# A Mamba layer on one core: the sum over states by accumulating transposes, with the gate applied to tokens on partitions

## The chip, the core and the metric

The kernel runs on one core of a Trainium2 chip. Its engines are TensorE (PE, matrix products; its weight loads are listed apart as PEld), VectorE (DVE), ScalarE (ACT), GpSimd (POOL) and SyncE (SP), which here only issues DMAs. Each engine works through its own instructions in the order of the program; between engines only semaphores order the work. The metric is the time of one execution on the device in microseconds (us).

## The reference, cut to what matters

Four layers run one after the other on 32 sequences of 256 tokens and 128 features in float32: linear attention, a feed-forward layer, a Mamba layer, and the feed-forward layer again. The change touches the Mamba layer alone:

```python
xz = x @ W_in                      # 128 -> 512
xc, z = jnp.split(xz, 2, axis=-1)  # 256 inner channels each
xc = silu(conv(xc))                # causal, 4 taps, one filter per channel
B_ssm = (xc @ W_xproj)[..., 16:]   # 16 states
delta = softplus(xc @ W_dt + b_dt)
deltaA = exp(delta[..., None] * -exp(A_log))
dx = delta * xc
# per token t:
s = dA_t * s + dx_t[:, :, None] * B_t[:, None, :]
y = einsum('bdn,bn->bd', s, B_t) + Dp * x_t
out = (y * silu(z)) @ W_out
```

The reference of the whole kernel also normalises each layer's input and adds its output to x, as the code below does.

## The kernel before, in words

x stays in SBUF as `x_res`. The Mamba layer works through 16 units (`u`) of 512 tokens, that is two sequences. The 256 inner channels are two halves (`h`) of 128, which lie on the partitions; tokens lie along the free axis. The 16 states are taken two at a time, so a unit has 16 steps `k`: steps 0 to 7 are half 0, steps 8 to 15 half 1. One step is

- `exps`: ACT writes the decay exp(delta·A) of two states into a PSUM buffer (two buffers);
- `drive`: dx·B of two states into one of 8 SBUF state buffers, on POOL for steps 0, 4, 7, 8 and 15, on DVE for the other eleven; DVE reads dx from the PSUM tile `ps_dx`, where ACT puts it (`copy_dx`), and for half 1 its first drive is that of step 9;
- `scan`: DVE runs the recurrence over 1024 elements;
- `read`: POOL multiplies the scanned states by B, in place;
- `reduce`: PE adds the two states into the PSUM tile `ps_y`, with the identity as weights and 512 tokens streaming. The first reduce of a half is preceded by the product with diag(Dp), which starts the sum.

When a half is summed, DVE gates it (`take_y`: `ps_y` times silu(z)) into `y_gated`; PE may start the next half in `ps_y` only then. `project_out` multiplies both gated halves by W_out into `bank_b`, and `add_out` on DVE adds them to x.

Two more PSUM tiles, `bank_a` (the profile calls it `mamba_ps_t`) and `bank_b`, carry everything else of the next units in turn: the transposed input of unit u+2, its z, its convolution, then for unit u+1 B and the two products for delta. The order of all of this is written by hand as loops over `k`, one per engine. A slot `k` of PE sums step `k-2` and then does one piece of the other work. A slot of ACT computes the decay of step `k+1` and then its other pieces; a slot of DVE issues the drive of step `k+2` and then the scan of step `k`; a slot of POOL issues a drive of step `k+4`, if it has one, and then the read of step `k`. `over_units` runs this body for every unit with the first two and the last two unrolled. Every slot is in order: where ACT waits for PE, the decays behind wait too.

## Time and profile before

| | us |
|---|---|
| median of three runs | 1309.82 |
| the three runs | 1308.39, 1310.59, 1309.82 |
| the profiled execution's own time | 1311.65 |
| its span, first to last instruction | 1309.9 |
| its mean granted TensorE clock | 0.955 of full speed |

The stages lie one after the other in the span: attention to about 260, the first feed-forward layer to 332, the Mamba layer to 1239, the second feed-forward layer to the end. The Mamba layer is nearly 70% of the time. In the page's 40 slices (33 us each) it is slices 11 to 38:

```profile
PE   5899999779688898988889889888888988987688
DVE  4999999879289999999999999999999999899788
ACT  3544444377575756757566575765756657554295
POOL 5888878688189999999999999999999999999796
PEclk9999999979889998989989999998998999989989
```

Each digit is the busy share of a slice in tenths; PEclk is the granted TensorE clock in tenths of full speed. DVE and POOL stand at 9 throughout the Mamba layer, PE at 8 or 9 with its clock now and then below full, ACT between 5 and 7.

### The profile page before, as it was taken

Reading aid. Unit: us, or ns where it says so; the run is one execution under the profiler, and the core shown is the slowest. Engines: PE = TensorE matmul, PEld = TensorE weight load, DVE = VectorE, ACT = ScalarE, POOL = GpSimd, SP = SyncE. Lnnn points to the kernel's source line nnn. Section 1 sums busy time; section 2 is a strip of 40 time slices with the busy share of each in tenths; the row PEclk is TensorE's granted clock in tenths of the full one; section 3 lists DMA queues with packets and bytes.
Section 4 is the critical chain, followed back from the end, with each engine's and each line's share of the span. In section 5 each row is a group of like instructions: output and inputs, shape, how many; then the busy total and the mean of one; then the engine's idle time right before and its main releaser. Section 6 shows DMA issues by size and latency. Waiting matters only on the chain. (4 is left out here: it accounts for less than half of the span.)

```text
span 1309.9 us, 14848 instructions
## 1 busy us (share of the span) xinstructions
PE 1121.7 (86%) x3680; PEld 592.4 (45%) x3680; DVE 1178.5 (90%) x1467; ACT 772.7 (59%) x1365; POOL 1151.3 (88%) x819
## 2 busy tenths in 40 slices
PE   5899999779688898988889889888888988987688
PEld 3676666657233343343333334334333333432366
DVE  4999999879289999999999999999999999899788
ACT  3544444377575756757566575765756657554295
POOL 5888878688189999999999999999999999999796
PEclk9999999979889998989989999998998999989989
DMA  5000000000040303113031130311303113030002
GB/s 179 1 1 0 0 0 0 1 1 2 33 188 39 129 0 130 77 54 130 1 129 77 54 129 0 129 69 62 130 0 129 74 56 129 1 129 0 1 33 97
DMA packets 14816, 78.37 MB, mean 60 GB/s; under 512 B 2848, under 2 KB 3616, under 8 KB 6432
## 3 DMA queue, kind: packets, MB, share of 16 engines
q1 hardware_dynamic: 14752, 77.70, 14.9%
q14 instruction: 47, 0.39, 0.1%
q8 instruction: 17, 0.28, 0.1%
HBM read 72.98 MB, written 4.72 MB: 59 GB/s over the span
## 5 line engine op out<-in xcount | busy, mean ns | idle before, releaser
L870 POOL TENSOR_TENSOR mamba_states<-mamba_states,mamba_b_all 128x1024 f32<-128x1024 f32 x256 | 597.9, 2362 | 31.8 <-DVE mamba_states L923 31.8
L923 DVE TENSOR_TENSOR_SCAN mamba_states<-mamba_decay,mamba_states 128x1024 f32<-128x1024 f32 x256 | 577.2, 2275 | 17.9 <-ACT mamba_decay L1149 17.9
L970 PE MATMUL mamba_ps_y<-mamba_states,ident 128*128 128x512 f32 x1024 | 498.6, 617 | 40.4 <-POOL mamba_states L870 40.3
L1149 ACT ACTIVATE mamba_decay<-mamba_delta,mamba_a_neg 128x510 f32<-128x510 f32 x512 | 331.1, 680 | 201.8 <-DVE mamba_states L923 199.4
L970 PEld LDWEIGHTS mamba_ps_y<-mamba_states,ident 128*128 128x128 f32 x1024 | 193.4, 196 | 304.9 <-issue 213.5
L913 DVE TENSOR_TENSOR mamba_states<-mamba_ps_dx,mamba_b_all 128x1024 f32<-128x1024 f32 x176 | 211.8, 1204 | 11.3 <-ACT mamba_ps_dx L1140 10.9
L864 POOL TENSOR_TENSOR mamba_states<-mamba_dx,mamba_b_all 128x1024 f32<-128x1024 f32 x80 | 188.9, 2361 | 0.2
L625 PE MATMUL att_ps_sum<-att_kv,att_triangle 128*128 128x288 f32 x512 | 142.5, 411 | 18.1 <-POOL att_kv L495 17.3
L495 POOL TENSOR_TENSOR att_kv<-att_qk,att_v_one 128x1152 f32<-128x1152 f32 x64 | 137.8, 2174 | 8.9 <-DVE att_qk L538 7.6
L625 PEld LDWEIGHTS att_ps_sum<-att_kv,att_triangle 128*128 128x128 f32 x512 | 91.6, 191 | 49.7 <-POOL att_kv L495 21.7
L970 PE MATMUL mamba_ps_y<-mamba_xc,mamba_d_diag 128*128 128x512 f32 x64 | 45.4, 798 | 70.4 <-DVE mamba_y_gated L931 70.4
L556 DVE TENSOR_REDUCE att_num_den<-att_prod 128x144 f32<-128x1152 f32 x64 | 91.0, 1422 | 12.4 <-ACT att_prod L719 11.2
L547 DVE TENSOR_TENSOR att_prod<-att_ps_sum,att_qk 128x576 f32<-128x576 f32 x128 | 94.3, 737 | 5.7 <-PE att_ps_sum L625 5.6
L377 ACT ACTIVATE ffn_xn<-x_res,ffn_shift,ffn_rstd 128x128 f32<-128x128 f32 x128 | 52.7, 483 | 29.9 <-POOL ffn_shift L247 29.9
L970 PE MATMUL mamba_bank_b<-mamba_xt,mamba_w_tap 128*128 128x512 f32 x128 | 59.8, 591 | 0.0
L970 PE MATMUL mamba_ps_t<-mamba_xt,mamba_w_tap 128*128 128x512 f32 x128 | 57.9, 594 | 0.0
L857 POOL TENSOR_TENSOR mamba_dx<-mamba_delta,mamba_xc 128x1024 f32<-128x1024 f32 x16 | 37.6, 2348 | 21.9 <-DVE mamba_delta L905 21.9
L158 ACT ACTIVATE att_xn<-x_res,att_shift,att_rstd 128x128 f32 (+1 forms) x64 | 26.3, 482 | 49.7 <-POOL att_shift L149 49.7
L510 POOL TENSOR_TENSOR att_att<-att_num_den,att_inv_den 128x256 f32<-128x256 f32 x32 | 20.2, 632 | 40.0 <-DVE att_inv_den L562 40.0
L970 PEld LDWEIGHTS mamba_ps_y<-mamba_xc,mamba_d_diag 128*128 128x128 f32 x64 | 11.6, 226 | 96.6 <-DVE mamba_y_gated L931 96.1
L613 PE MATMUL att_ps_qkv<-w_qkv,att_xt 128*128 128x384 f32 x128 | 49.4, 511 | 3.1 <-DVE att_qk L538 2.4
L1096 ACT COPY mamba_xt<-mamba_ps_t 128x512 f32<-128x512 f32 x16 | 9.4, 587 | 69.5 <-PE mamba_ps_t L167 69.5
(125 smaller groups left out, 1536.3 us busy)
## 6 DMA issues: line engine op xcount, KB each, us to landing
mamba_b_all<-b_rows SPq DMA_DIRECT2D x64, 1024.0 KB, 7.6
out_x<-x_res SPq DMA_DIRECT2D x16, 256.0 KB, 2.0
x_res<-in_x SPq DMA_DIRECT2D x1, 3584.0 KB, 13.2
x_res<-in_x SPq DMA_DIRECT2D x1, 512.0 KB, 3.6
...
```

The costliest lines, as they stand in the source:

```text
L377: op = nc.scalar.activation(xn[:, u % 2, j * P:(j + 1) * P], unit(u, j * P, (j + 1) * P), ACT.Identity, bias=shift[:, u % NR, j:j + 1], sc ...
L495: nc.gpsimd.tensor_tensor(kv[:, s, t], k.broadcast_to([P, H, HE, HD]), v.broadcast_to([P, H, HE, HD]), ALU.mult).then_inc(kv_ready, 1)
L547: nc.vector.tensor_tensor(out, sums, q.unsqueeze(3).broadcast_to([P, NBK, HB, HE, HD]), ALU.mult).then_inc(prod_ready, 1)
L556: nc.vector.tensor_reduce(num_den[:, t], prod[:, t, :, :, 0:HD + t], AX_X, ALU.add).then_inc(reduced, 1)
L613: op = nc.tensor.matmul(ps_qkv[:, t, 0:3 * D], xt[:, par, j * P:(j + 1) * P], w_qkv[:], start=True, stop=True)
L625: op = nc.tensor.matmul(ps_sum[:, n % 2, b, 0:BC], triangle[:], kv[:, s, t, h:h + HB].rearrange("p h e d -> p (h e d)"), start=True, stop= ...
L864: nc.gpsimd.tensor_tensor(states[:, k % NSC], dx[:, ph % 2, h, :].unsqueeze(1).broadcast_to([P, GS, UC]), b_all[:, ph % 2, GS * j:GS * (j ...
L870: nc.gpsimd.tensor_tensor(states[:, k % NSC], states[:, k % NSC], b_all[:, ph % 2, GS * j:GS * (j + 1), :], ALU.mult).then_inc(read_out, 1)
L913: nc.vector.tensor_tensor(states[:, k % NSC], ps_dx[:].unsqueeze(1).broadcast_to([P, GS, UC]), b_all[:, ph % 2, GS * j:GS * (j + 1), :], A ...
L923: nc.vector.tensor_tensor_scan(flat, decay[:, k % ND].rearrange("p n s t -> p (n s t)"), flat, 0.0, ALU.mult, ALU.add).then_inc(scanned, 1)
L970: return nc.tensor.matmul(out, lhsT, rhs, start=start, stop=stop)
L1149: op = nc.scalar.activation(decay[:, k % ND, g, :, 1:SEQ], seqs(delta[:, ph % 2, h, :])[:, :, 1:SEQ], ACT.Exp, scale=a_neg[:, h, n:n + 1])
```

## The change

The sum over states now ends with tokens on the partitions. `reduce` no longer streams 512 tokens over identity weights twice a step; it loads 128 columns of a state as weights, streams the identity over them in transpose mode, and lets the transposes add up in `ps_y`: 8 transposes of 128x128 a step where two products of 128x512 stood. The diag(Dp) product has its operands swapped and is cut into four pieces, and so is z (`z_matrix`), so that z is laid out as the sum is. `take_y` is the same DVE instruction on the new layout. W_out needs channels on the partitions again, so PE transposes each gated half (`turn_y`, four transposes into `bank_b` for half 0 and `bank_a` for half 1), ACT copies it to SBUF (`copy_y`), and `project_out` reads that copy. The second z product and its copy each move to a later slot. `y_gated` has one buffer instead of two.

```diff
--- before.py
+++ after.py
@@ -803,7 +803,8 @@
         delta = m.sb("delta", [P, 2, DI, UC])
         dx = m.sb("dx", [P, 2, DI, UC])
         states = m.sb("states", [P, NSC, GS, UC])
-        y_gated = m.sb("y_gated", [P, 2, DI, UC])
+        y_gated = m.sb("y_gated", [P, DI, UC])
+        y_t = m.sb("y_t", [P, DI, UC])
 
         zeros_ready, decay_zeroed = m.sem("zeros_ready"), m.sem("decay_zeroed")
         a_exp_ready, a_ready = m.sem("a_exp_ready"), m.sem("a_ready")
...
@@ -927,8 +929,8 @@
 
                 dve.wait_ge(reduced, u * NI + (h + 1) * NJ)
                 dve.wait_ge(gate_ready, u + 1)
-                after(dve, out_ready, u - 1)
-                nc.vector.tensor_tensor(y_gated[:, ph % 2, h, :], ps_y[:], z_gate[:, ph, h, :],
+                after(dve, y_turned, DI * (u - 1) + h + 1)
+                nc.vector.tensor_tensor(y_gated[:, h, :], ps_y[:], z_gate[:, ph, h, :],
                                         ALU.mult).then_inc(y_taken, 1)
 
             def add_out(u):
@@ -977,9 +979,12 @@
                 bank, sem = ((bank_a, z0_ready), (bank_b, z1_ready))[h]
                 pe.wait_ge(xt_ready, u + 1)
                 if h == 1:
-                    after(pe, x_ready, u - 2)
-                mm(seqs(bank[:]), w_in[:, (DI + h) * P:(DI + h + 1) * P], xt[:, :, TAPS - 1:TAPS - 1 + SEQ],
-                   True, True).then_inc(sem, 1)
+                    after(pe, y_copied, DI * (u - 2) + 1)
+                for j in range(TU):
+                    t0 = TAPS - 1 + j * P % SEQ
+                    op = mm(bank[:, j * P:(j + 1) * P], xt[:, j * P // SEQ, t0:t0 + P],
+                            w_in[:, (DI + h) * P:(DI + h + 1) * P], True, True)
+                op.then_inc(sem, 1)
 
             def conv(u, h, taps=range(TAPS)):
 
@@ -1004,6 +1009,7 @@
                     pe.wait_ge(xc_ready, u + 1)
                 else:
                     pe.wait_ge(b_t_ready, u + 1)
+                    after(pe, y_copied, DI * (u - 1))
                 for i in range(DI):
                     op = mm(bank[:], w_dt[:, i, h * P:(h + 1) * P], xc[:, ph % 2, i, :], i == 0, i == DI - 1)
                 op.then_inc(sem, 1)
@@ -1012,18 +1018,36 @@
                 h, j = divmod(k, NJ)
                 if j == 0:
                     after(pe, y_taken, DI * u + h)
-                    mm(ps_y[:], d_diag[:, h, :], xc[:, ph % 2, h, :], True, False)
+                    for t in range(TU):
+                        nc.tensor.matmul(ps_y[:, t * P:(t + 1) * P], xc[:, ph % 2, h, t * P:(t + 1) * P],
+                                         d_diag[:, h, :], start=t == 0, stop=False, skip_group_check=True)
                 pe.wait_ge(read_out, u * NI + k + 1)
                 for g in range(GS):
-                    op = mm(ps_y[:], consts["ident"][:], states[:, k % NSC, g, :], False, j == NJ - 1 and g == GS - 1)
+                    for t in range(TU):
+                        op = nc.tensor.matmul(ps_y[:, t * P:(t + 1) * P], states[:, k % NSC, g, t * P:(t + 1) * P],
+                                              consts["ident"][:], start=False, stop=j == NJ - 1 and g == GS - 1,
+                                              is_transpose=True, skip_group_check=True)
                 op.then_inc(reduced, 1)
 
-            def project_out(u, ph, last):
-                pe.wait_ge(y_taken, DI * (u + 1))
+            def turn_y(u, h, last=False):
+
+                bank = (bank_b, bank_a)[h]
+                pe.wait_ge(y_taken, DI * u + h + 1)
+                if h == 0:
+                    after(pe, x_ready, u)
+                elif not last:
+                    pe.wait_ge(b_t_ready, u + 3)
+                for t in range(TU):
+                    op = nc.tensor.transpose(bank[:, t * P:(t + 1) * P], y_gated[:, h, t * P:(t + 1) * P],
+                                             consts["ident"][:])
+                op.then_inc(y_turned, 1)
+
+            def project_out(u, last):
+                pe.wait_ge(y_copied, DI * (u + 1))
                 pe.wait_ge(delta_ready, DI * NU if last else DI * (u + 2) + 1)
                 for j in range(TU):
                     for h in range(DI):
-                        op = mm(bank_b[:, j * P:(j + 1) * P], y_gated[:, ph % 2, h, j * P:(j + 1) * P], w_out[:, h, :],
+                        op = mm(bank_b[:, j * P:(j + 1) * P], y_t[:, h, j * P:(j + 1) * P], w_out[:, h, :],
                                 h == 0, h == DI - 1)
                 op.then_inc(out_ready, 1)
 
@@ -1056,15 +1080,19 @@
                         b_matrix(u + 1, (ph + 1) % 4)
                     if k == 4 and not last:
                         dt_matrix(u + 1, (ph + 1) % 4, 0)
+                    if k == 5 and not first:
+                        turn_y(u - 1, 1, last)
                     if k == 6 and not last:
                         dt_matrix(u + 1, (ph + 1) % 4, 1)
                     if k == 8 and not first:
-                        project_out(u - 1, (ph + 3) % 4, last)
+                        project_out(u - 1, last)
                     if k == 10 and is_unit(u + 2):
                         transpose(u + 2)
                     if k == 11 and is_unit(u + 2):
                         z_matrix(u + 2, 0)
-                    if k == 12 and is_unit(u + 2):
+                    if k == 12:
+                        turn_y(u, 0)
+                    if k == 13 and is_unit(u + 2):
                         z_matrix(u + 2, 1)
                     if k == 14 and is_unit(u + 2):
                         conv(u + 2, 0)
@@ -1074,8 +1102,8 @@
             over_units(pe, body, 4)
             for k in range(NI - LAG, NI):
                 reduce(NU - 1, (NU - 1) % 4, k)
-            pe.wait_ge(x_ready, NU - 1)
-            project_out(NU - 1, (NU - 1) % 4, True)
+            turn_y(NU - 1, 1, True)
+            project_out(NU - 1, True)
 
         @block.scalar
         def _(act):
@@ -1138,6 +1166,12 @@
                 act.wait_ge(dx_ready, u + 1)
                 after(act, dve_driven, u * NVD + h * FIRST_HALF)
                 nc.scalar.copy(ps_dx[:], dx[:, ph % 2, h, :]).then_inc(dx_copied, 1)
+
+            def copy_y(u, h):
+                bank = (bank_b, bank_a)[h]
+                act.wait_ge(y_turned, DI * u + h + 1)
+                after(act, out_ready, u)
+                nc.scalar.copy(y_t[:, h, :], bank[:]).then_inc(y_copied, 1)
 
             def exps(u, ph, k):
                 h, j = divmod(k, NJ)
@@ -1173,6 +1207,10 @@
                         exps(u + 1, (ph + 1) % 4, 0)
                     if k == 2 and not last:
                         silu(u + 1, (ph + 1) % 4)
+                    if k == 5 and not first:
+                        copy_y(u - 1, 1)
+                    if k == 12:
+                        copy_y(u, 0)
                     if k == 5:
                         copy_dx(u, ph, 1)
                     if k == 9 and is_unit(u + 2):
@@ -1181,7 +1219,7 @@
                         copy_xt(u + 2)
                     if k == 12 and is_unit(u + 2):
                         copy_z(u + 2, (ph + 2) % 4, 0)
-                    if k == 13 and is_unit(u + 2):
+                    if k == 14 and is_unit(u + 2):
                         copy_z(u + 2, (ph + 2) % 4, 1)
                     if last:
                         continue
@@ -1195,6 +1233,7 @@
                         copy_dx(u + 1, (ph + 1) % 4, 0)
 
             over_units(act, body, 4)
+            copy_y(NU - 1, 1)
```

How the order moves, in three places. First PE, in slots 10 to 15 of a unit, from the first sum of half 1 on (`mamba_ps_t` is bank_a, `mamba_xn` the normalised input; `w_in` and `mamba_xt` make z, `w_tap` the convolution). Before:

```order
L970 MATMUL mamba_ps_y<-mamba_xc,mamba_d_diag 128x512
L970 MATMUL mamba_ps_y<-mamba_states,ident 128x512 x2
L167 MATMUL mamba_ps_t<-ident,mamba_xn 128x128 x4
L970 MATMUL mamba_ps_y<-mamba_states,ident 128x512 x2
L970 MATMUL mamba_ps_t<-mamba_xt,w_in 128x512
L970 MATMUL mamba_ps_y<-mamba_states,ident 128x512 x2
L970 MATMUL mamba_bank_b<-mamba_xt,w_in 128x512
```

The same place now:

```order
L1022 MATMUL mamba_ps_y<-mamba_d_diag,mamba_xc 128x128 x4
L1027 MATMUL mamba_ps_y<-ident,mamba_states 128x128 x8
L167 MATMUL mamba_ps_t<-ident,mamba_xn 128x128 x4
L1027 MATMUL mamba_ps_y<-ident,mamba_states 128x128 x8
L972 MATMUL mamba_ps_t<-w_in,mamba_xt 128x128 x4
L1027 MATMUL mamba_ps_y<-ident,mamba_states 128x128 x8
L1041 MATMUL mamba_bank_b<-ident,mamba_y_gated 128x128 x4
L1027 MATMUL mamba_ps_y<-ident,mamba_states 128x128 x8
L972 MATMUL mamba_bank_b<-w_in,mamba_xt 128x128 x4
```

The transposes of the gated half 0 stand behind the sum of step 10, and the second z behind the sum of step 11, one step later than before.

Second ACT, slots 11 to 14 of a unit (`mamba_decay` are the decays, two rows a step; `mamba_z_gate` the copies of z). Before:

```order
L1096 COPY mamba_xt<-mamba_ps_t 128x2x256
L1149 ACTIVATE mamba_decay<-mamba_delta,mamba_a_neg 128x2x255 x2
L1102 COPY mamba_z_gate<-mamba_ps_t 128x512
L1149 ACTIVATE mamba_decay<-mamba_delta,mamba_a_neg 128x2x255 x2
L1102 COPY mamba_z_gate<-mamba_bank_b 128x512
L1149 ACTIVATE mamba_decay<-mamba_delta,mamba_a_neg 128x2x255 x2
```

Now (the last row is the copy of dx for the next unit's half 0, which before stood right behind the last decays above):

```order
L1124 COPY mamba_xt<-mamba_ps_t 128x2x256
L1183 ACTIVATE mamba_decay<-mamba_delta,mamba_a_neg 128x2x255 x2
L1174 COPY mamba_y_t<-mamba_bank_b 128x512
L1130 COPY mamba_z_gate<-mamba_ps_t 128x512
L1183 ACTIVATE mamba_decay<-mamba_delta,mamba_a_neg 128x2x255 x4
L1130 COPY mamba_z_gate<-mamba_bank_b 128x512
L1168 COPY mamba_ps_dx<-mamba_dx 128x512
```

A copy that waits for PE now stands ahead of the first copy of z, and the second copy of z stands between the decays of step 15 and the copy of dx.

Third PE in slots 3 to 8 of a unit, now (`w_b` makes B, `w_dt` the two products for delta, `w_out` the output):

```order
L972 MATMUL mamba_ps_t<-mamba_xc,w_b 16x512 x2
L1027 MATMUL mamba_ps_y<-ident,mamba_states 128x128 x8
L972 MATMUL mamba_bank_b<-mamba_xc,w_dt 128x512 x2
L1027 MATMUL mamba_ps_y<-ident,mamba_states 128x128 x8
L1041 MATMUL mamba_ps_t<-ident,mamba_y_gated 128x128 x4
L1027 MATMUL mamba_ps_y<-ident,mamba_states 128x128 x8
L972 MATMUL mamba_ps_t<-mamba_xc,w_dt 128x512 x2
```

Before, it read the same without the fifth row and with 128x512 products in place of the sums. The fifth row, the turn of half 1 of the unit before, stands behind the sum of step 3 of this unit; on ACT its copy stands in slot 5, ahead of the copy of dx for half 1.

## Rows read from the trace of the kernel before

**Rows 1.** Page, part 1: busy time, share of the span, instructions.

```profile
PE 1121.7 (86%) x3680; PEld 592.4 (45%) x3680; DVE 1178.5 (90%) x1467; ACT 772.7 (59%) x1365; POOL 1151.3 (88%) x819
```

**Rows 2.** Windows, 13 units: us, busy PE PEld DVE ACT POOL, clock, DMA share, GB/s.

```profile
457.10:1167.20 710.10, 626.00 (x1560) 271.79 (x1560) 672.45 (x526) 450.70 (x712) 681.08 (x335) 0.96 0.19 78
```

**Rows 3.** Groups by line on PE: shapes, count, busy, mean ns, idle before.

```profile
L970 PE MATMUL mamba_ps_y<-mamba_states,ident 128*128 128x512 f32 x1024 | 498.6, 617 | 40.4 <-POOL mamba_states L870 40.3
L970 PE MATMUL mamba_bank_b<-w_out,mamba_y_gated 128*128 128x128 f32 x256 | 31.2, 275 | 0.8 <-issue 0.8
```

**Rows 4.** Timeline of PE, two units and the layer's start: start, us, instruction, idle before.

```profile
338.48 1.11 PE L167 MATMUL mamba_ps_t<-ident,mamba_xn 128*128 128x128 f32 x4 [7.40 <-ACT mamba_xn L158]
...
567.83 2.08 PE L970 MATMUL mamba_ps_y<-mamba_xc,mamba_d_diag 128*128 128x512 f32 x2 [3.47 <-DVE mamba_y_gated L931]
569.69 3.62 PE L970 MATMUL mamba_ps_y<-mamba_states,ident 128*128 128x512 f32 x4
...
622.65 1.13 PE L970 MATMUL mamba_ps_y<-mamba_xc,mamba_d_diag 128*128 128x512 f32 x2 [3.49 <-DVE mamba_y_gated L931]
623.62 1.88 PE L970 MATMUL mamba_ps_y<-mamba_states,ident 128*128 128x512 f32 x4
625.33 0.60 PE L167 MATMUL mamba_ps_t<-ident,mamba_xn 128*128 128x128 f32 x4
```

**Rows 5.** Windows after the first half is gated, in two units.

```profile
567.80:573.10 5.30, 5.27 (x6) 2.09 (x7) 5.30 (x4) 0.12 (x1) 5.30 (x3) 0.50 0.00 0
...
622.60:626.00 3.40, 3.35 (x11) 1.83 (x12) 3.40 (x4) 0.18 (x2) 3.40 (x2) 1.00 0.01 2
```

**Rows 6.** Timeline of DVE in the same units and the one behind.

```profile
575.71 2.29 DVE L923 TENSOR_TENSOR_SCAN mamba_states<-mamba_decay,mamba_states 128x1024 f32<-128x1024 f32 x1 [1.30 <-ACT mamba_decay L1149]
578.34 2.29 DVE L923 TENSOR_TENSOR_SCAN mamba_states<-mamba_decay,mamba_states 128x1024 f32<-128x1024 f32 x1 [0.34 <-ACT mamba_decay L1149]
581.52 1.23 DVE L913 TENSOR_TENSOR mamba_states<-mamba_ps_dx,mamba_b_all 128x1024 f32<-128x1024 f32 x1 [0.89 <-ACT mamba_ps_dx L1140]
...
606.89 1.20 DVE L913 TENSOR_TENSOR mamba_states<-mamba_ps_dx,mamba_b_all 128x1024 f32<-128x1024 f32 x1
...
621.34 0.66 DVE L936 TENSOR_TENSOR x_res<-mamba_bank_b,x_res 128x512 f32 x1
...
649.53 0.69 DVE L931 TENSOR_TENSOR mamba_y_gated<-mamba_ps_y,mamba_z_gate 128x512 f32<-128x512 f32 x1 [2.44 <-PE mamba_ps_y L970]
```

**Rows 7.** Timeline of POOL: reads of steps 3, 10 and the next 3.

```profile
601.50 2.35 POOL L870 TENSOR_TENSOR mamba_states<-mamba_states,mamba_b_all 128x1024 f32<-128x1024 f32 x1
...
621.50 2.37 POOL L870 TENSOR_TENSOR mamba_states<-mamba_states,mamba_b_all 128x1024 f32<-128x1024 f32 x1 [1.43 <-DVE mamba_states L923]
...
655.63 2.35 POOL L870 TENSOR_TENSOR mamba_states<-mamba_states,mamba_b_all 128x1024 f32<-128x1024 f32 x1
```

**Rows 8.** Timeline of ACT: copies of dx, the decays behind, delta's softplus, second z.

```profile
580.73 0.57 ACT L1140 COPY mamba_ps_dx<-mamba_dx 128x512 f32<-128x512 f32 x1
581.24 1.30 ACT L1149 ACTIVATE mamba_decay<-mamba_delta,mamba_a_neg 128x510 f32<-128x510 f32 x2
...
603.89 0.57 ACT L1140 COPY mamba_ps_dx<-mamba_dx 128x512 f32<-128x512 f32 x1
...
606.07 0.67 ACT L1130 ACTIVATE mamba_dt_ln1p<-mamba_bank_b,b_dt 128x512 f32<-128x512 f32 x1
...
608.01 0.63 ACT L1135 ACTIVATE mamba_dt_ln1p<-mamba_dt_ln1p 128x512 f32<-128x512 f32 x1
...
631.18 0.59 ACT L1102 COPY mamba_z_gate<-mamba_bank_b 128x512 f32<-128x512 f32 x1 [0.60 <-PE mamba_bank_b L970]
```

**Rows 9.** Timeline of DVE, the end of the Mamba layer.

```profile
1235.86 0.69 DVE L931 TENSOR_TENSOR mamba_y_gated<-mamba_ps_y,mamba_z_gate 128x512 f32<-128x512 f32 x1 [5.68 <-PE mamba_ps_y L970]
...
1238.71 0.69 DVE L936 TENSOR_TENSOR x_res<-mamba_bank_b,x_res 128x512 f32<-128x512 f32 x1 [2.16 <-PE mamba_bank_b L970]
```

5 lines of the change are left out of this document (3 added, 2 removed).

## The prediction

> **What bounds the kernel now.** I read the page's busy times first: DVE and POOL lead, PE is close behind, ACT has room [rows 1]. The page's chain of waits covers only the last layer, so I went on by stages. The window over 13 whole units of the Mamba layer lasts 710.1 us, 54.62 us a unit, with DVE busy 672.45, POOL 681.08 and PE 626.0 [rows 2]. So a unit costs DVE 51.73 us and POOL 52.39 us of work, and each idles between 2 and 3 us of it. Only this idle time can be won, since the change leaves DVE's and POOL's instructions as they are: 54.62 - 52.39 = 2.2 us a unit at the very most.
>
> What is this idle time? DVE's timeline shows two kinds of unit, about in turn. In the one, the clock of PE falls while PE waits 3.47 us for `take_y`; PE then takes to 573.1 over one diag product and one sum [rows 4], at a clock of 0.50 [rows 5]. ACT's copies of x and z wait for PE, the decays wait behind them in order, and DVE waits 1.30 + 0.34 + 0.89 = 2.53 us [rows 6]. In the other the clock holds at 1.00 over the same place [rows 5], but at the next `take_y` PE is late with the half's last sums, and DVE waits 2.44 us [rows 6]. POOL waits for DVE at its read of step 10, 1.43 us here [rows 7]. PE is thus the cause of nearly all idle time that counts, though it is not the busiest engine.
>
> **What the change costs and saves, part by part.** The sum over states: a pass of a 128x512 product takes 0.43 us from start to start (four passes from 623.62 to 625.33 [rows 4]), and a product is two passes, so a step's two products cost 1.72 us. A 128x128 transpose is one pass: the four at 625.33 last 0.60 us with a tail, so they stream at 0.11 us each [rows 4], and the 128x128 products of the output, 275 ns each alone, overlap to 31.2 / 256 = 0.12 us [rows 3]. Eight transposes are 0.88 us: 0.84 us less a step, 13.4 us less PE time a unit. That a transpose adds into PSUM is not in the trace; its price lies between 0.11 us and the 0.24 us that each takes at the low clock (four in 1.11 us [rows 4]). I take 0.11, the row of the same shape at full clock; at 0.24 nothing would be saved. The diag product and z in four pieces cost the same as in one (8 passes of 0.11 for 2 of 0.43). New are 8 transposes a unit on PE, 0.9 us, and two copies on ACT of 0.57 us each, as the copies of dx take [rows 8]. `take_y` stays one DVE instruction of 0.69 us.
>
> What this removes: PE's late last sums (2.44 us) go. Between the second convolution parts PE saves 0.84 us on each of five sums, 4.2 us, more than the wait.
>
> What it adds is in ACT's order. At half 0, ACT now waits for the turn of y ahead of the copy of z, and the second copy of z stands between the decays of step 15 and the copy of dx, where DVE waits. At full clock, counted from PE's start after `take_y`: diag 0.89, sum 0.88, transposes 0.44, the copy of x, sum, z product, sum and turn: y is copied at 5.4 to 5.9, and the decays of step 14 are just in time. The second z comes behind the sum of step 11, and its copy (0.5 us from start to start) delays dx: DVE waits about 0.6 us. If the clock is low at the start, it costs more. PE now gets to this wait earlier, idle about 6 us where it was 3.5 us, so I expect the clock to be low here in most units. If it rises 5.3 us after PE's start, as in the unit at 567.8 [rows 5], the decays of step 14 come 1.7 us late, and dx 0.2: 1.9 us. If it rises at 3.4 or 6.8 us, 1.1 or 2.9 us.
>
> At half 1 it adds a loop that wasn't there. The turn stands behind the sum of step 3, which waits for POOL's read of step 3; its copy stands ahead of the copy of dx, for which DVE's drive of step 9 waits. From the end of that read to the drive: hand-over 0.1, eight transposes and four with their tail 1.48, hand-over 0.05, copy 0.5 to the next start, copy of dx 0.57, hand-over 0.2: 2.9 us. In the unit shown the read ends at 603.85 [rows 7] and the drive starts at 606.89 [rows 6]: 3.04 us. It fits by 0.1 us only, where the copy of dx at 603.89 [rows 8] had 2.4 us to spare. From that drive to the end of the scan of step 10 DVE needs 621.34 - 606.89 = 14.45 us [rows 6], POOL takes it up 0.16 us later, and from there to the end of its next read of step 3 it needs 657.98 - 621.50 = 36.48 us [rows 7]. Behind the late copy of dx stand the decays of step 7 (start 0.51 us later, 1.23 us) and the softplus of delta, 2.57 us (606.07 to 608.64) [rows 8]; DVE would want delta 0.35 us sooner. The loop: 2.9 + 14.45 + 0.16 + 36.48 + 0.35 = 54.3 us. DVE's own round is 51.73 + 0.35 + 1.9 = 54.0 us, or 53.2 to 55.0 us with the clock's 1.1 to 2.9.
>
> So the idle time moves from one cause to another. With the units changing between the two rounds I take 54.5 us for 54.62. From the first gate to the last body that is 14 units: -1.7 us. At the end of the layer the last sum comes 0.8 us sooner, but turn, copy and hand-overs (0.6 + 0.6 + 0.2) stand between the last `take_y` and the product, where DVE waits 2.16 us now [rows 9]: +0.6 us. The start has no cover to lose. Sum: 1311.65 - 1.7 + 0.6 = 1310.5 us for the profiled execution, which lay 1.8 us above the median of the runs, so 1309 us.
>
> **The rivals.** *The clock stays low past half 0.* Slower. With PE's work a quarter smaller (48.2 - 13.4 + 0.9 = 35.7 us a unit), long idle stretches and only short pieces of work between, the clock may not come back before the long convolution of slot 14. For it: in 567.8 to 573.1 PE was busy 5.27 of 5.30 us before it came back [rows 5], and now it would wait for ACT and POOL within as much time. Against: in attention, with many short products and waits, the page's slices have it at nine tenths or more all along. The price, all at half clock: diag 1.72, sum 1.76, transposes 0.88 (4.4); sum 6.2, z 7.9, sum 9.7, turn with tail 10.8; copies of y and z to 11.9, decays of step 14 at 13.2, where DVE wants them at 8.7: 4.5 us, and 0.2 for dx. A unit is 51.73 + 4.7 + 0.35 = 56.8 us, 2.2 us more, 31 us over 14: 1341 us. It decides from a rise later than about 6 us after the start.
>
> The row shows PE idle or lightly loaded, then 0.50 [rows 4, 5]. The Trainium skill (TensorE: Matmul & The Clock Gate, Part 4: PE-mode transpose) says that transposes do not count as busy for the clock as products do. By it the transposes, now most of PE's instructions, would keep the clock low, and this rival's time would hold; no run here shows it yet, for all transposes of the kernel before stand in fours among products.
>
> *The loops do not bind.* Faster. If hand-overs are shorter and POOL runs further ahead than in the unit at 603.85, what is left is POOL's 52.39 and about 0.6 of waiting: 53.0 us, 1.6 us less, 23 us over 14 units: 1288 us. For it: the loop binds by tenths of a microsecond. Against: POOL, being busier than DVE, can only fall back when DVE's stalls go, and that tightens the loop.
>
> *The transposes don't save.* If an adding transpose costs up to 0.24 us, PE is as loaded as before, and the twelve transposes in the loop of half 1 cost 0.13 us more each: 54.3 + 1.6 = 55.9 us a unit, 1328 us. It is the change not doing what it says.
>
> **How the numbers follow.** Stalls exchanged: 0.47, at 1309 us, its own range 1303 to 1317 (54.1 to 55.1 us a unit). Clock low: 0.28, at 1341 us, and more if half 1 catches it too, up to 1365 us. Loops slack: 0.18, at 1288 us. Dear transposes: 0.07, at 1328 us. The range 1293 to 1345 leaves out the best part of the third case and the worst of the second. Under 0.2%, 2.6 us, a measurement of this kernel cannot tell a change. The first case gives 0.17 to faster, 0.17 to no change and 0.13 to slower; with the others: faster 0.35, same 0.17, slower 0.48.
>
> **What would show it.** Sums of about 0.9 us a step and a busy PE some 13 us less a unit show the saving; no wait of DVE for `ps_y` but the last shows the removed stall. A wait of DVE's drive for `ps_dx` at step 9, tied to the end of POOL's read of step 3, shows the loop. Waits of ACT's copy of y for PE, then of DVE's scan for the decay of step 14, with the clock at 0.50, show the clock's part; their length tells the first case from the second. A unit of 53 us with DVE and POOL both over 98% busy would prove the forecast wrong on the one side, a unit over 56 us on the other.

## The result, and the profile after

| | before | after |
|---|---|---|
| median of 8 runs each, us | 1310.45 (1308.39 to 1311.39) | 1315.12 (1311.63 to 1315.65) |
| profiled execution, us | 1311.65 | 1315.51 |
| its span, us | 1309.9 | 1313.8 |
| mean granted TensorE clock | 0.955 | 0.914 |

The change makes the kernel slower by a third of a per cent: ratio 1.0033, with the interval 1.0024 to 1.0042. I had forecast 1309 us, slightly faster. The time lies inside the range of 1293 to 1345, on the other side of no change.

First the page's busy times and three of its groups: out<-in, shapes, count, then busy us, mean ns, idle time before and what ended it. They answer to [rows 1, 3].

```profile
PE 962.9 (73%) x5216; PEld 716.7 (55%) x5216; DVE 1182.9 (90%) x1467; ACT 784.0 (60%) x1397; POOL 1151.5 (88%) x819
...
L925 DVE TENSOR_TENSOR_SCAN mamba_states<-mamba_decay,mamba_states 128x1024 f32<-128x1024 f32 x256 | 578.2, 2277 | 24.5 <-ACT mamba_decay L1183 23.4
...
L1027 PE MATMUL mamba_ps_y<-ident,mamba_states 128*128 128x128 f32 x2048 | 295.1, 294 | 138.5 <-POOL mamba_states L872 138.5
L915 DVE TENSOR_TENSOR mamba_states<-mamba_ps_dx,mamba_b_all 128x1024 f32<-128x1024 f32 x176 | 212.3, 1207 | 12.1 <-ACT mamba_ps_dx L1168 11.2
```

PE is busy 158.8 us less. Its sums fall from 498.6 us to 295.1, 0.79 us a step with the low clock's share in both. DVE and POOL do what they did. So the saving is real, and it lands on an engine that was already waiting: PE now idles 138.5 us for POOL's reads, against 40.4.

The window over 13 whole units, as in [rows 2], and two stretches after half 0 is gated in one of them (columns: us, busy of PE, PEld, DVE, ACT, POOL, granted clock, DMA share, GB/s):

```profile
459.10:1165.70 706.60, 489.83 (x2808) 363.42 (x2808) 676.46 (x526) 459.26 (x738) 681.27 (x335) 0.92 0.20 79
676.90:681.50 4.60, 4.57 (x21) 4.58 (x22) 4.60 (x4) 0.12 (x1) 4.60 (x3) 0.50 0.02 4
681.50:685.00 3.50, 3.25 (x29) 3.02 (x27) 3.50 (x2) 2.00 (x4) 3.50 (x2) 0.98 0.00 0
```

706.60 us for 13 units is 54.35 us each, where 54.62 stood. PE has 37.7 us of work in each, 10.5 less than before. The units are thus a little faster, and yet the kernel is slower. Going from one `take_y` of half 0 to the next in DVE's timeline shows how. Before, the units took 54.2 or 54.8 to 55.0 us, about in turn, and the last 49.1. Now they take 54.8, then 54.3 each, except for two of 55.6; the 14th takes 52.6 and the last 51.9. By stages of the span:

| stage | before | after | difference |
|---|---|---|---|
| start to second layer's first instruction (same code) | 265.7 | 267.1 | +1.4 |
| from there to the first `take_y` | 136.6 | 137.2 | +0.6 |
| first `take_y` to that of the last unit but one (14 units) | 764.9 | 761.4 | -3.5 |
| from there to the last unit's first `take_y` | 49.1 | 51.9 | +2.8 |
| to the last `take_y` | 19.5 | 18.6 | -0.9 |
| last `take_y` to the next layer's first transpose | 9.1 | 12.6 | +3.5 |

The sum is +3.9 us, the difference of the spans; the layer behind takes 65.0 us in both. The first row can't be the change's: no instruction there differs, and over the 14 profiled executions of this study the point lies between 264.36 and 267.07 us. Nor is the second shown to be: the changed kernel and its variants, which share their code up to there, take 136.3 to 137.2 us for it, and the kernel as changed happens to be at the upper end of both.

**A steady unit.** The loop of half 1, in the timelines of POOL, PE, ACT and DVE (start, us, engine, line, instruction, idle before and what ended it):

```profile
709.95 2.35 POOL L872 TENSOR_TENSOR mamba_states<-mamba_states,mamba_b_all 128x1024 f32<-128x1024 f32 x1
712.35 1.09 PE L1027 MATMUL mamba_ps_y<-ident,mamba_states 128*128 128x128 f32 x8 [1.02 <-POOL mamba_states L872]
713.28 0.60 PE L1041 MATMUL mamba_ps_t<-ident,mamba_y_gated 128*128 128x128 f32 x4
713.91 0.59 ACT L1174 COPY mamba_y_t<-mamba_ps_t 128x512 f32<-128x512 f32 x1 [1.66 <-PE mamba_ps_t L1041]
714.40 0.59 ACT L1168 COPY mamba_ps_dx<-mamba_dx 128x512 f32<-128x512 f32 x1
715.20 1.20 DVE L915 TENSOR_TENSOR mamba_states<-mamba_ps_dx,mamba_b_all 128x1024 f32<-128x1024 f32 x1
...
730.08 2.36 POOL L872 TENSOR_TENSOR mamba_states<-mamba_states,mamba_b_all 128x1024 f32<-128x1024 f32 x1 [1.56 <-DVE mamba_states L925]
```

POOL's read of step 3 ends at 712.30 and DVE's drive starts at 715.20: 2.90 us, with sum, turn and two copies between. POOL's next wait for DVE ends at 730.08, 14.88 us behind the drive. With the 36.48 us of [rows 7] that makes 54.26 us, the length of ten of the fourteen units. Here DVE shows no wait at the drive, only 0.39 us ahead of the three scans: they end at 715.28, just when dx is there. In ten of the fourteen units it waits 0.15 to 1.22 us for dx at this place. The row alone does not say which round holds the unit, DVE's own or this loop; experiments 1, 2 and 4 do.

**The last unit and the layer's end**, in the timelines of ACT, DVE and PE:

```profile
1202.52 0.59 ACT L1174 COPY mamba_y_t<-mamba_ps_t 128x512 f32<-128x512 f32 x1 [4.47 <-PE mamba_ps_t L1041]
1203.62 1.22 DVE L915 TENSOR_TENSOR mamba_states<-mamba_ps_dx,mamba_b_all 128x1024 f32<-128x1024 f32 x1 [2.55 <-ACT mamba_ps_dx L1168]
...
1236.96 1.11 PE L1041 MATMUL mamba_ps_t<-ident,mamba_y_gated 128*128 128x128 f32 x4 [0.79 <-DVE mamba_y_gated L933]
1238.75 3.79 PE L972 MATMUL mamba_bank_b<-w_out,mamba_y_t 128*128 128x128 f32 x16 [0.68 <-ACT mamba_y_t L1174]
1242.57 0.69 DVE L938 TENSOR_TENSOR x_res<-mamba_bank_b,x_res 128x512 f32<-128x512 f32 x1 [5.67 <-PE mamba_bank_b L972]
```

The unit that ends at the last unit's gate had no waits at all before: DVE and POOL are both busy for 49.14 of 49.14 us in the first of these windows of the kernel before.

```profile
1167.18:1216.32 49.14, 38.73 (x84) 15.29 (x84) 49.14 (x32) 21.78 (x35) 49.14 (x22) 0.90 0.00 1
1230.00:1239.00 9.00, 7.20 (x27) 3.40 (x25) 1.16 (x3) 0.00 (x0) 3.78 (x2) 1.00 0.00 0
```

No later unit is prepared there and DVE has less to do, but POOL's read still releases PE, and the copy of dx still stands behind the copy of y. Now DVE waits 2.55 us. At the end, the turn and the output product run at half clock: four transposes in 1.11 us and the product in 3.79, and DVE waits 5.67 us where it waited 2.16 [rows 9] at full clock (second window). This low clock is no fixed part of the change: in the profiled executions of its eleven variants below, the stretch of 12.6 us takes 10.4 us every time.

### The profile page after: what moved, and what is told of

Read it like the earlier page. It is cut to its first block and busy times, and to the rows that moved or that the text cites. A ratio compares the mean times of both kernels' runs of the same rounds, so it can differ in the third digit from the quotient of the medians.

```text
span 1313.8 us, 18047 instructions
## 1 busy us (share of the span) xinstructions
PE 962.9 (73%) x5216; PEld 716.7 (55%) x5216; DVE 1182.9 (90%) x1467; ACT 784.0 (60%) x1397; POOL 1151.5 (88%) x819
## 5 line engine op out<-in xcount | busy, mean ns | idle before, releaser
L925 DVE TENSOR_TENSOR_SCAN mamba_states<-mamba_decay,mamba_states 128x1024 f32<-128x1024 f32 x256 | 578.2, 2277 | 24.5 <-ACT mamba_decay L1183 23.4
L1027 PE MATMUL mamba_ps_y<-ident,mamba_states 128*128 128x128 f32 x2048 | 295.1, 294 | 138.5 <-POOL mamba_states L872 138.5
L1027 PEld LDWEIGHTS mamba_ps_y<-ident,mamba_states 128*128 128x128 f32 x2048 | 255.3, 153 | 211.5 <-POOL mamba_states L872 179.2
L915 DVE TENSOR_TENSOR mamba_states<-mamba_ps_dx,mamba_b_all 128x1024 f32<-128x1024 f32 x176 | 212.3, 1207 | 12.1 <-ACT mamba_ps_dx L1168 11.2
L1022 PE MATMUL mamba_ps_y<-mamba_d_diag,mamba_xc 128*128 128x128 f32 x256 | 54.3, 378 | 132.1 <-DVE mamba_y_gated L933 132.1
L1022 PEld LDWEIGHTS mamba_ps_y<-mamba_d_diag,mamba_xc 128*128 128x128 f32 x256 | 46.4, 271 | 140.0 <-DVE mamba_y_gated L933 139.5
L556 DVE TENSOR_REDUCE att_num_den<-att_prod 128x144 f32<-128x1152 f32 x64 | 91.0, 1422 | 12.3 <-ACT att_prod L719 11.2
L972 PE MATMUL mamba_ps_t<-mamba_xt,mamba_w_tap 128*128 128x512 f32 x128 | 63.1, 638 | 0.0
L510 POOL TENSOR_TENSOR att_att<-att_num_den,att_inv_den 128x256 f32<-128x256 f32 x32 | 20.2, 631 | 40.0 <-DVE att_inv_den L562 40.0
```

What stands on the lines that cost most here:

```text
L556: nc.vector.tensor_reduce(num_den[:, t], prod[:, t, :, :, 0:HD + t], AX_X, ALU.add).then_inc(reduced, 1)
L915: nc.vector.tensor_tensor(states[:, k % NSC], ps_dx[:].unsqueeze(1).broadcast_to([P, GS, UC]), b_all[:, ph % 2, GS * j:GS * (j + 1), :], A ...
L925: nc.vector.tensor_tensor_scan(flat, decay[:, k % ND].rearrange("p n s t -> p (n s t)"), flat, 0.0, ALU.mult, ALU.add).then_inc(scanned, 1)
L972: return nc.tensor.matmul(out, lhsT, rhs, start=start, stop=stop)
L1022: nc.tensor.matmul(ps_y[:, t * P:(t + 1) * P], xc[:, ph % 2, h, t * P:(t + 1) * P], d_diag[:, h, :], start=t == 0, stop=False, skip_group_ ...
L1027: op = nc.tensor.matmul(ps_y[:, t * P:(t + 1) * P], states[:, k % NSC, g, t * P:(t + 1) * P], consts["ident"][:], start=False, stop=j == N ...
```

## The experiments

Unit lengths below go from one `take_y` of half 0 to the next, in the profiled execution. Ratios are against the kernel before on the same chip.

### 1. The turn of half 1 one slot earlier, and one slot later

```diff
-                    if k == 5 and not first:
+                    if k == 4 and not first:     # e1; in e2: k == 6
                         turn_y(u - 1, 1, last)
```

> The changed kernel with one move: the turn of half 1 (four transposes on PE) stands ahead of the sum of step 3 instead of behind it, so it no longer waits for POOL's read of step 3. Theory (the loop read of step 3 -> sum -> turn -> copy of y -> copy of dx -> drive of step 9 -> scan of step 10 -> read of step 10 sets the unit's length, 54.3 us): the loop opens, what is left is DVE's own round of 51.7 us plus about 1.4 us of waits at half 0, so 53.1 to 53.4 us a unit; over 14 units -13 to -16 us, and the last unit's 2.5 us wait for dx goes too: 1297 to 1300 us. Rival (the low clock at half 0, or the busy DVE and POOL themselves, set the unit): no change, 1313 to 1316 us.

> The changed kernel with the turn of half 1 moved one sum later, behind that of step 4. Theory of the loop: POOL's drive of step 8 and read of step 4, 4.6 us, come into the loop: unit 58.9 us, 14 units +64 us, about 1380 us. Rival (the loop is not what binds): PE and ACT have room, at most a few us more, under 1325 us.

Earlier: 1300.08 us (1295.84 to 1307.17, 7 runs), ratio 0.9927 [0.9901, 0.9953]. The runs spread over 11 us, for which the record shows no cause; the lowest of the ones before is 1308.39. The units take 52.9 to 54.4 us, the last again 49.1. DVE's waits for dx fall from 11.2 us to 5.1; those for the decays hardly change (23.4 to 22.7). Six of the units still take 54.0 to 54.4 us. In each of them DVE waits 1.7 to 2.1 us at half 0, for the decays of step 14 or, once, for dx. The waits for decays in the whole kernel (us in all, count, longest):

```profile
DVE mamba_states L925 <- ACT mamba_decay L1183: 22.7, 27, 2.1
```

So behind the loop stood DVE's own round with its waits at half 0, in some units about as long as the loop. Later: 1394.95 us, one run, with two units at 58.9 us and most at 60.2. The waits of DVE for dx are 92.8 us, where the kernel as changed has 11.2. One wait in the timeline of the later turn, of all engines:

```profile
624.68 1.97 PE L1027 MATMUL mamba_ps_y<-ident,mamba_states 128*128 128x128 f32 x8 [3.51 <-POOL mamba_states L872]
626.45 1.06 PE L1041 MATMUL mamba_ps_t<-ident,mamba_y_gated 128*128 128x128 f32 x4
...
628.65 1.22 DVE L915 TENSOR_TENSOR mamba_states<-mamba_ps_dx,mamba_b_all 128x1024 f32<-128x1024 f32 x1 [5.52 <-ACT mamba_ps_dx L1168]
```

The sums of steps 3 and 4 stand 4.61 us apart (712.35 and 716.96 in the changed kernel); moved that far, the loop adds 4.6 us a unit, and 1.3 us more where sum and turn run at half clock (1.97 and 1.06 us here, 1.09 and 0.60 at 712.35). Moved the other way it goes slack. The same four transposes, moved by one slot to either side, span 95 us. So the loop through half 1 set the changed kernel's unit; this is shown.

### 2. Products in PE's idle time, so that the clock stays up at half 0

`warm(u)` streams four products of 128x512 into `bank_a` in PE's idle stretch ahead of half 1's first sum; the input's transposes overwrite them.

```diff
+            def warm(u):
+                after(pe, delta_ready, DI * u)
+                for _ in range(4):
+                    mm(bank_a[:], consts["ident"][:], ..., True, True)
...
+                    if k == 9 and is_unit(u + 2):
+                        warm(u + 2)
```

> The changed kernel with four more 128x512 products a unit on PE (3.4 us of work whose result is overwritten), put into PE's idle time ahead of the first sum of half 1, so that the clock is at full when half 1 starts. Theory of the loop: DVE's waits at half 0 shrink from 1.3 us towards 0.6 us, but the loop through half 1 still sets the unit at 54.3 us, so the time stays within 3 us of 1315. Rival (the clock that falls before half 1 is what costs): 0.7 to 0.8 us a unit, 1304 us.

1313.06 us (1310.26 to 1314.58, 10 runs), ratio 1.0022 [1.0012, 1.0032]. The clock is at full when half 0 is gated, and DVE's waits for the decays fall from 23.4 us to 4.9. The units stay at 54.3 to 55.0. From DVE's waits of this kernel (us in all, count, longest):

```profile
DVE mamba_states L915 <- ACT mamba_ps_dx L1175: 30.7, 24, 3.1
```

The waits for dx rise from 11.2 us to 30.7. The 18.5 us taken from one place came back as 19.5 us at another. The low clock at half 0 cost a wait, but no time, as long as the loop through half 1 was the longer round.

### 3. Transposes in the same place

```diff
-                for _ in range(4):
-                    mm(bank_a[:], consts["ident"][:], ..., True, True)
+                for _ in range(8):
+                    for t in range(TU):
+                        nc.tensor.transpose(bank_a[:, t * P:(t + 1) * P], w_out[:, 0, :], consts["ident"][:])
```

> The changed kernel with 32 transposes a unit on PE (3.5 us, written where they are overwritten) in the place where another run had four products: ahead of the first sum of half 1. Theory A (a transpose counts for the clock as a product does): the clock is at full when half 1 starts, as often as with the products. Theory B (transposes do not count): it is at half there in every unit, the first sum of half 1 takes 1.9 us instead of 1.0. By both the loop keeps the unit at 54.3 us: 1312 to 1316 us.

1312.74 us (1311.33 to 1314.12, 10 runs), ratio 1.0016 [1.0007, 1.0025]. PE's timeline, first with the products, then with the transposes:

```profile
672.42 3.70 PE L972 MATMUL mamba_ps_t<-w_out,ident 128*128 128x512 f32 x8 [1.86 <-DVE mamba_delta L907]
676.93 1.16 PE L1022 MATMUL mamba_ps_y<-mamba_d_diag,mamba_xc 128*128 128x128 f32 x8 [0.81 <-DVE mamba_y_gated L933]
```

```profile
671.02 3.71 PE L1036 MATMUL mamba_ps_t<-ident,w_out 128*128 128x128 f32 x32 [1.36 <-DVE mamba_delta L907]
675.53 1.16 PE L1022 MATMUL mamba_ps_y<-mamba_d_diag,mamba_xc 128*128 128x128 f32 x8 [0.80 <-DVE mamba_y_gated L933]
```

32 transposes last as long as four products (3.71 and 3.70 us) and hold the clock as well: the diag product behind them takes 1.16 us in both, where it takes 2.07 in the changed kernel. Over the 256 instructions of this group the mean is 297 ns in both kernels, 378 ns without a fill, and the granted clock over the 13 units is 0.96 in both, 0.92 without. As far as the clock goes, transposes work here as products do.

### 4. ACT's order at half 0 alone, in the kernel after and in the kernel before

The decays of step 14 go ahead of the copies of y and z, and the copy of dx ahead of the second copy of z.

```diff
-                    if k == 12:
+                    if k == 13:
                         copy_y(u, 0)
...
-                    if k == 12 and is_unit(u + 2):
+                    if k == 13 and is_unit(u + 2):
                         copy_z(u + 2, (ph + 2) % 4, 0)
-                    if k == 14 and is_unit(u + 2):
-                        copy_z(u + 2, (ph + 2) % 4, 1)
...
                         copy_dx(u + 1, (ph + 1) % 4, 0)
+                    if k == 14 and is_unit(u + 2):
+                        copy_z(u + 2, (ph + 2) % 4, 1)
```

> The changed kernel with ACT's order alone changed: the decays of step 14 stand ahead of the copies of y and of the first z, and the copy of dx ahead of the second copy of z. DVE's waits at half 0 (1.3 us for a decay, up to 0.2 us for dx) should go. Theory of the loop: the unit stays at 54.3 us and the time within 3 us of 1315, the wait only moves to the drive of step 9. Rival (half 0 sets the unit): 1.3 us a unit less, 1297 us.

> The kernel before (sums by products, channels on partitions) with ACT's order alone changed: the decays of step 14 ahead of the first copy of z, and the copy of dx ahead of the second. Theory: of the two kinds of unit the one with the low clock loses its 2.5 us of waits at half 0, but PE's late last sums (2.4 us at the gate of half 1) are not touched and come in every unit: within 3 us of 1310. Rival (DVE's waits at half 0 were all that mattered): 54.6 to 53 us a unit, 1287 us, and the transposes are not needed for the gain.

In the kernel after: 1308.87 us (1307.40 to 1313.61, 10 runs), ratio 0.9995 [0.9984, 1.0005]. As in experiment 2 the wait moves: 2.9 us for the decays, 25.8 for dx. Every unit is now at 54.2 or 54.3 but the first and the last two, so the steady unit did not change. The wait for dx is now DVE's longest in the units:

```profile
DVE mamba_states L915 <- ACT mamba_ps_dx L1168: 25.8, 20, 3.1
```

But I had expected 1315 within 3 us, and it is 6 less. The profiled executions differ by 8.0 us. The two units of 55.6 are gone, and the 14 units take 2.6 us less. 3.5 us lie ahead of the first `take_y`, in code that is the same, and 2.2 us in the layer's end, which ran at full clock. How the 6 us between the medians divide is open.

In the kernel before: 1306.76 us (1305.05 to 1308.00, 8 runs), ratio 0.9967 [0.9956, 0.9978]. Its waits for the decays fall from 17.9 us to 7.7, while those for the late last sums rise from 20.5 us to 35.1:

```profile
DVE mamba_y_gated L931 <- PE mamba_ps_y L970: 35.1, 16, 5.2
```

There too the stall went to the next late thing on the list, this time PE's work, and a third of a per cent remained.

### 5. Both moves

> The changed kernel with both moves together: the turn of half 1 ahead of the sum of step 3, and on ACT the decays of step 14 ahead of the copies of y and z and the copy of dx ahead of the second copy of z. Theory (two rounds compete, the loop through half 1 at 54.3 us and DVE's round with its waits at half 0 at 53 to 54.3 us): with both opened, what is left is POOL's work of 52.4 us with some 0.3 us of waits, 52.6 to 53.0 us a unit, 14 units -18 to -24 us against the changed kernel: 1290 to 1295 us. Rival (a further wait behind them, for instance PE's sums at the low clock): 53.5 us or more a unit, no better than the early turn alone, 1299 us.

The edits of e1 and e4 together. 1289.95 us (1288.30 to 1290.78, 4 runs), ratio 0.9837 [0.9818, 0.9856]. The units alternate between 52.3 and 53.5 us or little more, the last takes 49.3. POOL waits for DVE 8.1 us in the whole kernel, where it was 30.0. Alone, the early turn gave 15.0 us and ACT's order 6.3; together they give 25.2, more than the sum, as each alone leaves the other round to hold the unit. No run takes the saving of the transposes away with both rounds slack, so how much of the 25 us hangs on it is not shown. What DVE still waits for is, beside delta at the layer's start, the last sums again:

```profile
DVE mamba_y_gated L933 <- PE mamba_ps_y L1027: 16.8, 13, 5.3
```

### 6. The sums as products, without the transpose mode

```diff
                         op = nc.tensor.matmul(ps_y[:, t * P:(t + 1) * P], states[:, k % NSC, g, t * P:(t + 1) * P],
                                               consts["ident"][:], start=False, stop=j == NJ - 1 and g == GS - 1,
-                                              is_transpose=True, skip_group_check=True)
+                                              skip_group_check=True)
```

> The changed kernel with the sums as plain products of 128x128, states as weights and the identity streaming, no transpose mode: two passes instead of one, 16 of 0.11 us a step. Theory of the loop: 0.89 us more stand between the read of step 3 and the drive of step 9 (the turn itself is unchanged), 55.2 us a unit, and PE's late last sums come back: 1327 to 1335 us. Rival (PE's load does not matter now): 1315 us. If a transpose saved less than a pass, the difference of PE's busy time against 0.88 us a step shows it.

1382.49 us (1382.07 to 1383.93, 4 runs), ratio 1.0546 [1.0527, 1.0565]: far above what I expected. The group of the sums on PE:

```profile
L1027 PE MATMUL mamba_ps_y<-ident,mamba_states 128*128 128x128 f32 x4096 | 517.5, 283 | 17.2 <-POOL mamba_states L872 16.5
```

Twice as many passes, 517.5 us against 295.1: 0.87 us a step. That is the 0.84 us that I gave the transpose mode, so the price of the operation is confirmed. What I had mis-sized is what hangs on it. I had counted the dearer transposes in the loop of half 1 alone. DVE's timeline shows half 0 as well:

```profile
625.02 1.23 DVE L915 TENSOR_TENSOR mamba_states<-mamba_ps_dx,mamba_b_all 128x1024 f32<-128x1024 f32 x1 [2.85 <-ACT mamba_ps_dx L1168]
...
649.48 2.29 DVE L925 TENSOR_TENSOR_SCAN mamba_states<-mamba_decay,mamba_states 128x1024 f32<-128x1024 f32 x1 [1.66 <-ACT mamba_decay L1183]
654.86 2.29 DVE L925 TENSOR_TENSOR_SCAN mamba_states<-mamba_decay,mamba_states 128x1024 f32<-128x1024 f32 x1 [3.10 <-ACT mamba_decay L1183]
```

Every sum that stands on PE ahead of a piece that ACT copies delays that copy, and the decays behind it: 66.4 us of waits for decays and 35.7 for dx. PE's late last sums, which I had expected back, did not come: DVE waits for `ps_y` once, at the layer's end. The rival of the dear transposes would have been worth some 5%, not the 1.4% that I worked out.

The Trainium skill (Perfetto Trace Analysis, Transposes) asks that logical transposes use the transpose operation and not a standard product. The runs agree: for float32 the mode halves the passes here (2048 for 4096), and without it this kernel takes 67 us more.

### 7. The tail and the last unit, alone

e9: five products into `bank_a` between the last sums and ahead of the last turn, which overwrites them. e12: the turn early in the last unit only. e6: e5 with the five products.

```diff
+                    if last and k in (13, 14, 15):      # e9, e6
+                        warm_tail()
...
-                    if k == 5 and not first:
+                    if k == (4 if last else 5) and not first:      # e12
```

> The changed kernel with five products of 128x512 more on PE in the last unit, one behind each of the last sums (of steps 11 to 15), so that the clock is at full at the layer's end. Theory (in the profiled execution 3.5 us of the loss lie at the layer's end, 2.3 us of them because the last turn and the last product ran at half clock, in some executions and not in others): 1312 us, with runs closer together than the 1311.6 to 1315.7 us without it. Rival (the two groups of times come from elsewhere): still times of 1315 us and more, median unchanged.

> The changed kernel with the turn of half 1 ahead of the sum of step 3 in the last unit alone. Theory: DVE's wait of 2.5 us for dx in the last unit goes, all else stays: 2.5 us less, 1312.5 us. Rival (the last unit waits for something else as well): 1315 us.

> As the kernel with both moves, and in the last unit five products of 128x512 more on PE, one behind each of the last sums, written where nothing is read, so that the clock is at full when the last gated half is turned and projected. Theory (the layer's end costs 3.5 us more than before because turn, copy and product stand in a row and PE runs them at half clock): turn 0.5, product 1.8 and the last sum 0.7 us sooner, 2.5 to 3 us less than without the fill. Rival (the fill delays the sums, or the clock falls all the same): no change or 1 us more.

e9: 1312.13 us (1308.91 to 1312.52, 12 runs), ratio 1.0011 [1.0002, 1.0019]. The output product runs at full clock:

```profile
1235.81 2.05 PE L972 MATMUL mamba_bank_b<-w_out,mamba_y_t 128*128 128x128 f32 x16 [0.67 <-ACT mamba_y_t L1180]
...
1237.90 0.69 DVE L938 TENSOR_TENSOR x_res<-mamba_bank_b,x_res 128x512 f32<-128x512 f32 x1 [3.48 <-PE mamba_bank_b L972]
```

The product takes 2.05 us for 3.79 and the turn ahead of it 0.66 for 1.11; so DVE waits 3.48 us for 5.67, 2.2 us less. No run of it came near 1315. This does not show that the fill did it. All eleven variants have the full clock over the last product, and nine of them put nothing on PE in the last unit; e3 and e10, two of the nine, have medians of 1313.1 and 1312.7 us.

e12: 1310.34 us (1308.15 to 1310.82, 12 runs), ratio 0.9994 [0.9986, 1.0003]. The last unit takes 49.1 us, as it did before the change, and DVE's drive of step 9 has no wait in front of it:

```profile
1199.81 1.20 DVE L915 TENSOR_TENSOR mamba_states<-mamba_ps_dx,mamba_b_all 128x1024 f32<-128x1024 f32 x1
...
1235.29 2.05 PE L972 MATMUL mamba_bank_b<-w_out,mamba_y_t 128*128 128x128 f32 x16 [0.68 <-ACT mamba_y_t L1174]
```

It lies 4.8 us below the changed kernel, where I had expected 2.5. The last unit's 2.8 us are the edit's. In the profiled executions, 5.2 us apart, the other stages differ too, without a cause in the edit: 3.6 us less ahead of the first `take_y`, 2.4 more over the 14 units, 0.9 more in the last half, and 2.2 less at the layer's end, where the last product took 2.05 us at full clock with no fill at all.

e6: 1288.97 us (1288.04 to 1290.62, 4 runs), ratio 0.9832 [0.9813, 0.9850]: no gain over e5 that can be told. DVE's wait at the tail was 3.5 us in e5 already; the fill had nothing to give back.

### 8. What is left in the best version

e5, with two products into `bank_a` at the end of slot 13, ahead of the sum of step 12 and the convolution behind it, once `copy_z` has read the bank.

```diff
+                        pe.wait_ge(z0_copied, u + 3)
+                        for _ in range(2):
+                            mm(bank_a[:], consts["ident"][:], ..., True, True)
```

> The kernel with both moves (early turn, ACT's order) and two more products of 128x512 a unit on PE in its wait ahead of the sum of step 12, so that the convolution behind it runs at full clock. Theory (what is left of DVE's waits, 1.3 us at the gate of half 1 in some units, comes from a convolution at half clock, and makes units of 53.5 us beside those of 52.3 us): 0.5 us a unit less, 1283 us. Rival (the fill itself delays the sum and the convolution, or the longer units have another cause): 1289 us or more.

1287.38 us (1286.40 to 1288.55, 4 runs), ratio 0.9825 [0.9811, 0.9840]: 1.75% faster than the kernel before, the best version of this study, but not the 1283 I wrote. The waits for the last sums fall as expected, from 16.8 us to 5.8. Those for the softplus rise:

```profile
DVE mamba_delta L907 <- ACT mamba_dt_ln1p L1166: 31.2, 9, 20.2
```

They were 25.9 us in e5, of which one wait of 20.2 is the layer's start in both. The units still alternate (52.9, 53.6, 52.4, 53.5 and so on), so half of the stall moved once more.

## Why the prediction was wrong, point by point

**The saving per step** held. I took 0.84 us; the transpose mode alone is 0.87 (experiment 6). The removed stall was right too: DVE's waits for `ps_y` fell from 20.5 us to 5.3, of which 4.4 are the layer's last. That a transpose adds into PSUM at no price of its own is shown: eight take 1.04 to 1.09 us with their tail at full clock. The page's PE time fell 9.9 us a unit, less than the 12.5 net that I had counted, because more of it now runs at half clock (0.92 for 0.96 over the units).

**Half 0** was right in kind. PE waits 5.87 us for `take_y` (I wrote about 6), the clock is 0.50 over the next 4.6 us and then rises, and the decays of step 14 are late; the diag product takes 2.07 or 2.08 us in every unit, so the clock was low here not in most units but in all. The size was not: 0.8 to 1.5 us, where I took 1.9 and gave 1.1 to 2.9. The clock rose after 4.6 us and not 5.3. It did not matter, as experiments 2 and 4 show, since the other loop was the longer one. With that loop open (experiment 1) the same wait was 0.6 to 2.1 us, and there it set the longer units.

**The loop through half 1** was right in kind and in size: 2.90 us from read to drive, 54.3 us a unit. Here I went wrong only in the next line, by adding 0.2 us for units that change between the two rounds. The loop set ten units; two took 55.6 us. In these the clock was low at the start of half 1 as well, in PE's timeline:

```profile
757.99 2.07 PE L1022 MATMUL mamba_ps_y<-mamba_d_diag,mamba_xc 128*128 128x128 f32 x8 [3.32 <-DVE mamba_y_gated L933]
759.85 3.62 PE L1027 MATMUL mamba_ps_y<-ident,mamba_states 128*128 128x128 f32 x16
```

In the other units the first line's group takes 1.16 us here, and with ACT's order changed (e4) it does in all. PE came to the sum of step 3 at 767.95, 1.4 us after POOL's read had ended, and DVE waited 0.98 us for dx. Over the first 13 units the change won 1.85 us (708.82 for 710.67). The other 1.6 of the 3.5 us lie in the 14th unit, 52.59 us for 54.22. There POOL has 1.5 us less to do, and I take the loop to be that much shorter (after, the units 13 to 15 by windows):

```profile
1058.79:1113.10 54.31, 36.76 (x216) 27.33 (x216) 52.15 (x42) 35.43 (x58) 52.53 (x27) 0.94 0.20 78
1113.10:1165.69 52.59, 38.30 (x216) 28.33 (x216) 50.85 (x34) 34.05 (x54) 51.03 (x23) 0.92 0.20 81
1165.69:1217.58 51.89, 29.49 (x168) 25.84 (x168) 49.33 (x32) 22.79 (x37) 50.93 (x23) 0.77 0.00 0
```

**The sum over units stopped at the 14th.** "From the first gate to the last body that is 14 units" left the last unit out of the change: +2.8 us. The loop that I had found holds there too, and binds harder, since DVE gets to its drive sooner while POOL's read of step 3 does not: DVE has 49.3 us to do there, and POOL 50.9 by the last row above. This is the step that failed for certain; it has its row (DVE's 2.55 us for dx) and its run (e12: the unit takes 49.1 us again).

**The layer's end** is the other, in the profiled execution. I had +0.6 us: the last sum 0.8 us sooner, and 1.4 us for turn, copy and hand-overs at full clock. Sooner it came, by 0.9. But the 1.4 us measured 3.5. PE idles 1.06 to 1.29 us ahead of each of the last four sums, for POOL; the clock fell in the last of them (1.78 us, where the four before took 1.04 to 1.09), and over this sum, turn and product it was 0.51, where the kernel before had 1.00 in its last 9 us. After:

```profile
1234.40:1242.60 8.20, 6.67 (x28) 5.57 (x28) 0.72 (x2) 0.59 (x1) 0.00 (x0) 0.51 0.00 0
```

That is 1.7 us in the product and 0.5 in the turn, all of what was missed. At full clock the term was right: in all eleven variants the stretch takes 10.4 us for the 9.1 before, 1.3 us more. I had priced the half clock at half 0, where other work covers it, and not here, where nothing does. Where it falls differs between them: in e12 it was low over the four sums ahead of the turn (1.97 us each) and up again at the turn (0.66 us). How often it is low at the turn itself is open. The eight runs of the kernel after lie at 1311.6 to 1312.6 (three) and at 1315.1 to 1315.7 (five), and none of the twelve of e9 is above 1312.6. That the tail's clock makes the two groups fits both, but only one execution of each was profiled, and the runs of the kernel before, which has no turn, spread as far (1308.4 to 1313.3 over all of this study); it is not shown.

In sum, for the profiled execution: I had -1.7 + 0.6 = -1.1 us. Measured were -3.5 + 2.8 - 0.9 + 3.5 = +1.9 us, and +0.6 at the layer's start, which I had given nothing (one of its convolutions took 4.55 us instead of 3.91, as the clock rose later); this too lies within what executions of the same code differ by. The profiled executions differ by 3.9 us, of which 1.4 lie ahead of the layer, in code that is the same. Of the 4.7 us between the medians the last unit's 2.8 are shown by a run; what of the rest is the layer's end and what is something else is open, and no run isolates it.

**The rivals.** The clock that stays low past half 0 did not come; it was low at half 1 in two of fourteen units, at 1.3 us each. The transposes that don't save were refuted by their group's time. The slack loops did not come by themselves, but they are what e5 and e11 made: 1290 and 1287 us, against the 1288 that I had worked out for them.

I had set the rule of the Trainium skill (TensorE: Matmul & The Clock Gate, Part 4: PE-mode transpose), that transposes don't count as busy as products do, beside the rival of the low clock. Here, with float32, the measurement differs from the page. Experiment 3 shows it, and so does a place in the changed kernel where nothing but summing transposes runs, in PE's timeline and in the windows of granted clock:

```profile
1179.24 1.97 PE L1027 MATMUL mamba_ps_y<-ident,mamba_states 128*128 128x128 f32 x8 [3.52 <-POOL mamba_states L872]
1181.56 1.97 PE L1027 MATMUL mamba_ps_y<-ident,mamba_states 128*128 128x128 f32 x8 [0.34 <-POOL mamba_states L872]
1183.88 1.10 PE L1027 MATMUL mamba_ps_y<-ident,mamba_states 128*128 128x128 f32 x8 [0.35 <-POOL mamba_states L872]
```

```profile
1179.20:1183.40 4.20, 3.81 (x16) 3.14 (x16) 4.20 (x3) 1.30 (x2) 4.20 (x2) 0.50 0.01 4
1183.80:1187.30 3.50, 2.19 (x16) 1.72 (x16) 3.50 (x4) 1.30 (x2) 3.50 (x3) 1.00 0.00 0
```

The first two sums run at 0.50, that is 1.2 GHz, the third at 1.00, 2.4 GHz, with nothing but transposes on PE in between.
